# Attention and expert block on one core: later expert rows gathered into areas of their own, and the last conv norm's root split around the first step's queries and keys

## The chip, the core and the metric

The kernel runs on one core of a Trainium2 chip. The metric is device time in microseconds (us), lower is better. The core has five engines with a queue each: PE (TensorE, matmul), DVE (VectorE), ACT (ScalarE), POOL (GpSimd) and SP (SyncE, which only issues transfers). They meet through semaphores alone.

## What is computed

```python
x  = L0_attn_x                                   # 4 x 1024 x 128
xn = layernorm(x)                                # no gain, eps 1e-5
# attention branch
h = xn -> grouped conv (5 taps, 4 channels out of 1) -> gelu -> grouped conv back -> + xn
h = layernorm(h, ln0)                            # the "conv norm"
for i in range(4):                               # 4 layers, each on 4 batches: 16 steps
    q = gelu(h @ Wq + bq) + 0.21;  k = gelu(h @ Wk + bk) + 0.21;  v = h @ Wv + bv
    z = 1 / (q . mean(k) + 1e-6)                 # per head, 16 heads of 8
    out = (rope(q) @ (rope(k)^T v / n)) * z
    h = layernorm(out + h, lnA)
attn = layernorm(gelu(h @ W1 + b1) @ W2 + b2 + h, ln2)
# mixture-of-experts branch
shared = silu(xn @ sg) * (xn @ su) @ sd
scores = sigmoid(xn @ gate) + bias               # 64 experts in 8 groups, best 4 groups kept
topk_w, topk_i = top 6 of the kept scores; topk_w /= sum
routed = sum over the 6 experts e of  topk_w * (silu(xn @ eg[e]) * (xn @ eu[e])) @ ed[e]
return x + attn + shared + routed
```

## The kernel before, in words

There are 4096 tokens, as 32 tiles of 128 (TILES), 8 tiles to a batch (BT). All data is f32. A *half-batch* is 4 tiles, 512 tokens (CT, HALF); there are 8 of them (XCHUNKS).

**Stages.** The kernel loads x and normalizes it; routes the tokens and runs the convolutions and the shared expert; runs steps 0 to 4 of the attention (a step is one layer of one batch, 16 in all; `attention(0, EXPERTS_AT)`); runs the routed experts over two parts of 40 chunks (`pipeline`); runs steps 5 to 15; and ends with the feed-forward layer, its norm, and the sum that is stored.

**Routed experts.** The routing gives each token and each of its 6 choices (K) a row address. Tokens are in two parts (PARTS, 16 tiles each, TP), and each part in two groups of 8 tiles (GROUPS is 4, TG8 is 8). POOL *scatters*: for each choice k and group g it copies the weights of that choice beside the rows (line 489), waits for the copy (`weights_put`), and issues 8 indirect transfers, one a tile, into `rows_in` (line 493). Before the copy of k > 0 it waits until the group's transfers of k - 1 have landed (`scattered[g]`), since they read the column that is overwritten. SP loads the rows chunk by chunk (line 431; for part 1 only after `scatters_done(1)`), PE turns them (line 1487) and multiplies them (lines 1495 and 1514), DVE weights them (line 899), and SP stores them to `rows_out` (line 435). When a part's rows are all stored, POOL *gathers* (line 507): for each choice k, each group and each tile one indirect transfer fetches 128 rows into `routed`. Choice 0 is a plain write; choices 1 to 5 are added to what lies there by the transfer itself (`compute_op=ALU.add`), and so each waits for the landing of the one before it in its group. That makes 96 gathers a part, 192 in all, and the last of them are issued while the last stage runs. `routed` lies over the first normalized input (`xn_r`), whose last readers are the scatters.

**The arena.** One SBUF region of 16384 columns holds the expert weights until the experts are through. In the last stage it holds the hidden values (`fh`, 4096 columns), two pairs of 512-column buffers (`hb`, `ft`) and a gain (`ln2g_b`), 6272 columns together.

**The order on DVE around the first change.** DVE's instructions are in the order in which they are written. After the routing of part 1: the statistics of the convolved batches 2 and 3 (`conv_stats`); `conv_scale(False)`, which aggregates them (line 751) and finds the inverse root of 16 variances, by a shift and three Newton steps (`root_step`, lines 531, 533 and 535, each behind a drain), and then the scaled mean (line 762); a memset of `shift_m` (line 861); a wait for the routing table's store (`te_out`); then `attention(0, 5)`, whose first step does `key_mean(0)` (lines 769 and 771), `queries(0)` (787 and 788) and `keys(0)` (two halves of 798, 799 and 800). PE's first product of step 0's keys and values (line 1355) needs `keys(0)`. `key_mean` is needed by line 1375, `shift_m` by line 1383, and the conv norm's result (`stats_ready`) by ACT's `normalized(2)` (line 957), which is written behind step 1's projections.

**The last stage on DVE** (lines 910 to 944). For half-batches 0 to 5 in pairs (j, j+1), and then 6 and 7 one by one: `add_routed` adds the gathered rows to the sum (line 913; it waits for all 6 choices of the group), `ffn_stats` takes the statistics of the feed-forward result in PSUM (line 918, waits for PE's `ffn_down(j)`, lines 1431 and 1432), `scale_of` the inverse root (lines 547 and 521 to 535, its number of instructions the same for a pair or for one), `ffn_norm` normalizes and adds (lines 922 and 928). SP stores each half-batch then. PE's `ffn_down(j)` for j of 4 or more waits for `f2_read` of j - 4, set in `ffn_norm`.

```python
for p in range(PARTS):
    for r in range(RB):
        pool.wait_ge(rows_out[r], 16 * LOOPS * (p + 1))
    for k in range(K):
        for g in (2 * p, 2 * p + 1):
            if k:
                pool.wait_ge(gathered[g], 16 * TG8 * k)
```

## Time and profile before

| what | us |
|---|---|
| median of 3 runs | 718.32 |
| lowest and highest | 715.32, 719.92 |
| the profiled execution, its own time | 722.01 |
| its span in the profile | 720.20 |

The span is from the first to the last instruction of the profiled execution. The mean granted TensorE clock in it is 0.962 of full speed. A row of the timeline gives the start in us from the span's start, the duration in us, the engine, the line of the kernel, the operation with its tiles, and in brackets how long the engine was idle before it and what ended that ("issue": nothing that the profile shows). A row of groups gives count, busy us, mean ns of one, and idle time before them.

### The profile page before, as it was taken

What the parts mean: (1) busy time and instruction counts of PE and PEld (TensorE: products, weight loads), DVE (VectorE), ACT (ScalarE), POOL (GpSimd) and SP (SyncE); (2) the same over time, 40 slices, a digit from 0 to 9 for tenths busy, and PEclk for the clock granted to TensorE, in tenths of its full rate; (3) what the DMA queues carried; (4) which work ended last, traced back from release to release, by engine and by line L of the source; (5) the groups of instructions that cost most, each with busy time, mean ns of one, the idle gap of its engine ahead of it and who ended that gap; (6) DMA issues with size and microseconds to landing.
All of it is one profiled execution on the core that took longest, in us unless ns stands there. A gap on an engine that the chain in (4) does not pass through costs nothing.

```text
span 720.2 us, 15629 instructions
## 1 busy us (share of the span) xinstructions
PE 642.2 (89%) x4566; PEld 513.8 (71%) x4569; DVE 500.0 (69%) x1754; ACT 370.1 (51%) x766; POOL 495.8 (69%) x417
## 2 busy tenths in 40 slices
PE   0799878959999699999999999799999999999992
PEld 0743443327777599999999998577777777767772
DVE  5998579873787566666676766277878787853667
ACT  0654345434555365555555555255666555568330
POOL 1040677775777777775178888888877888888870
PEclk9979998988999899999999999899999999999997
DMA  9999999588111378988789997222222232323441
GB/s 290 216 129 392 178 338 393 176 288 344 50 51 50 107 238 267 270 267 250 230 262 245 256 246 197 40 36 36 35 48 41 35 37 34 38 35 37 66 75 47
DMA packets 71913, 114.68 MB, mean 159 GB/s; under 512 B 10675, under 2 KB 42805, under 8 KB 68917
## 3 DMA queue, kind: packets, MB, share of 16 engines
q1 hardware_dynamic: 41652, 88.76, 40.8%
q0 software_dynamic: 30208, 25.29, 19.0%
q8 instruction: 25, 0.41, 0.3%
q14 instruction: 28, 0.22, 0.1%
HBM read 55.02 MB, written 58.98 MB: 158 GB/s over the span
## 4 chain that ended last, share of the span: by engine, by line
PE 76%; DVE 9%; ACT 7%; DMA 3%; issue 2%; DVEq 1%; SPq 1%; ACTq 0%
PE bank L1514 10%; PE bank L1495 10%; PE bank L1355 8%; PE bank L1340 5%; PE bank L1487 5%; PE bank L1409 5%; PE bank L1185 5%; PE bank L1410 4%; PE bank L1419 4%; PE bank L1247 3%; PE bank L1431 3%; PE bank L1219 3%; PE bank L1503 2%; DMA arena<-x_pairs 2%; PE bank L1395 2%
## 5 line engine op out<-in xcount | busy, mean ns | idle before, releaser
L507 POOL DMA_INDIRECT xn_r<-rows_out,addr x192 | 285.0, 1484 | 78.1 <-issue 58.2
L493 POOL DMA_INDIRECT rows_in<-xn_r,addr x192 | 193.6, 1008 | 58.0 <-issue 51.3
L1495 PE MATMUL bank<-arena,u 128*128 x640 | 84.7, 275 | 0.3 <-ACT u L1142 0.3
L1514 PE MATMUL bank<-arena,u 128*128 x640 | 84.6, 275 | 0.0
L1495 PEld LDWEIGHTS bank<-arena,u 128*128 128x128 f32 x640 | 77.8, 192 | 0.6 <-issue 0.6
L1514 PEld LDWEIGHTS bank<-arena,u 128*128 128x128 f32 x640 | 77.8, 192 | 0.3 <-issue 0.2
L1142 ACT ACTIVATE u<-bank 128x512 f32<-128x512 f32 x80 | 47.6, 597 | 58.8 <-PE bank L1487 58.8
L1355 PE MATMUL bank<-u 128*128 128x130 f32 x512 | 65.3, 289 | 11.9 <-DVE u L800 11.9
L874 DVE TENSOR_TENSOR u<-u,bank 128x256 f32<-128x256 f32 x80 | 33.8, 422 | 59.0 <-ACT u L1150 57.5
L1355 PEld LDWEIGHTS bank<-u 128*128 128x128 f32 x512 | 63.7, 205 | 12.4 <-DVE u L800 12.4
L957 ACT ACTIVATE u<-u,nmr,rstd_r 128x128 f32<-128x128 f32 x160 | 63.5, 482 | 1.8 <-DVEq L763 1.6
L1340 PE MATMUL bank<-h_fm,w 128*128 128x512 f32 x128 | 61.2, 600 | 1.6 <-ACT u L1048 1.6
L1409 PE MATMUL bank<-w,u 128*128 128x128 f32 x256 | 53.7, 293 | 5.9 <-ACT w L1080 5.9
L899 DVE TENSOR_TENSOR u<-bank,row_w 128x512 f32<-128x512 f32 x80 | 55.4, 692 | 1.1 <-issue 0.4
L1410 PE MATMUL bank<-w,u 128*128 128x128 f32 x256 | 51.8, 285 | 0.0
L1487 PE MATMUL bank<-cst,u 128*128 128x128 f32 x320 | 47.9, 273 | 1.2 <-ACT h_fm L974 1.2
L974 ACT ACTIVATE h_fm<-bank,cols 128x512 f32<-128x512 f32 x40 | 31.1, 784 | 33.4 <-PE bank L1219 33.4
L1409 PEld LDWEIGHTS bank<-w,u 128*128 128x128 f32 x256 | 41.2, 202 | 9.0 <-ACT w L1080 9.0
L1150 ACT ACTIVATE u<-bank 128x256 f32<-128x256 f32 x80 | 30.6, 383 | 24.1 <-PE bank L1495 24.1
L1410 PEld LDWEIGHTS bank<-w,u 128*128 128x128 f32 x256 | 41.2, 203 | 0.0
L1185 PE MATMUL bank<-arena 96*128 96x512 f32 x64 | 37.1, 720 | 2.8 <-ACT w L982 1.9
L1487 PEld LDWEIGHTS bank<-cst,u 128*128 128x128 f32 x320 | 37.6, 142 | 1.4 <-issue 1.4
(177 smaller groups left out, 1198.1 us busy)
## 6 DMA issues: line engine op xcount, KB each, us to landing
rows_in<-arena SPq DMA_DIRECT2D x20, 1032.0 KB, 23.2
u<-rows_in SPq DMA_DIRECT2D x80, 258.0 KB
rows_out<-u SPq DMA_DIRECT2D x80, 256.0 KB
arena<-in_wgu SPq DMA_DIRECT2D x1, 4096.0 KB, 16.9
arena<-in_wed SPq DMA_DIRECT2D x1, 4096.0 KB, 27.6
arena<-x_pairs SPq DMA_DIRECT2D x16, 255.5 KB
rows_in<-xn_r,addr POOLq DMA_INDIRECT x192
xn_r<-rows_out,addr POOLq DMA_INDIRECT x192, 3.3
```

The source lines that it names most:

```text
L493: pool.indirect_dma_start(xs[p][:, :], bass.IndirectOffsetOnAxis(addr[:, q:q + 1].bitcast(U32), 0), xn_w[:, t, :], None).then_inc(scattere ...
L507: pool.indirect_dma_start(routed[:, t, :], None, ys[p][:, :], bass.IndirectOffsetOnAxis(addr[:, q:q + 1].bitcast(U32), 0), compute_op=ALU. ...
L899: dve.tensor_tensor(yo[r].rearrange("p (t f) -> p t f", f=H), bank[6 + b][:, :].rearrange("p (t f) -> p t f", f=H), row_w[:, r, :].unsquee ...
L957: ins = act.activation(xh[:, t, :], src[:, t, :], ACT.Identity, bias=nmr[:, r, t:t + 1], scale=rstd_r[:, r, t:t + 1])
L1185: pe.matmul(bank[g % 2][:, :], w1c[0:K6, g, :], x6[0:K6, b % 2, g, :], start=True, stop=True).then_inc(c1_ps, 1)
L1340: pe.matmul(bank[hf][:, :], wqkv[:, l, m, :], h_fm[:, b * N + hf * HALF:b * N + (hf + 1) * HALF], start=True, stop=True).then_inc(qk_ps, 1)
L1355: ins = pe.matmul(bank[3][:, 0:H + 2], part[:, t * P:(t + 1) * P], ht[r][:, t, :], start=(t == 0 and k == 0), stop=(t == BT - 1 and k == 1))
L1409: pe.matmul(o, qc[r][:, s:s + P], kva[:, :], start=True, stop=False)
L1410: ins = pe.matmul(o, qs[r][:, s:s + P], kvb[:, :], start=False, stop=True)
L1487: ins = pe.transpose(bank[b][:, t * P:(t + 1) * P], xg[r][:, t, 0:H], ident)
L1495: ins = pe.matmul(bank[2 + b][:, t * P:(t + 1) * P], xT[b][:, t * P:(t + 1) * P], wgu_sb[:, bass.ds(expert(r, t), 1), :].rearrange("p a v ...
L1514: ins = pe.matmul(bank[6 + b][:, t * P:(t + 1) * P], hT[b][:, t * P:(t + 1) * P], wed_sb[:, bass.ds(expert(r, t), 1), :].rearrange("p a v ...
```

## The change

It has four edits.

1. **Scatters** (POOL). The copy of the next group's weights is written ahead of the last of the present group's 8 scatters, instead of behind it. The wait for `scattered` goes with the copy.
2. **Gathers of part 1** (POOL). Group 2 is gathered as a whole and then group 3, instead of both in turn for each choice. Choice 0 is a plain write to `routed` (counted by a new semaphore, `placed`), choices 1 to 4 are plain writes into four areas of 2048 columns each that the arena has free (`spare`), and choice 5 is added by its transfer to `routed`. Part 0 is gathered as before.
3. **The last stage** (DVE). A new function, `sum_areas`, adds the four areas and the result to `routed` for one group, by four additions of 1024 elements a partition with three drains between and one behind. It is called for group 2 ahead of half-batch 0, and for group 3 between `ffn_stats` of half-batch 2 and `add_routed` of half-batch 3. Half-batches 4 and 5 are handled one by one, as 6 and 7 are.
4. **The conv norm's root** (DVE). `conv_scale(False)` is cut in two: the first part ends with the second Newton step; then come `queries(0)` and `keys(0)`, then `key_mean(0)`, the third Newton step with the scaled mean, and the memset of `shift_m`.

```diff
--- before.py
+++ after.py
@@ -200,7 +200,8 @@
         shs0, shs1, shh0, shh1 = carve(tmp, [HALF] * 4)
         shs, shh = [shs0, shs1], [shh0, shh1]
 
-        fh_r, hb0, hb1, ft0, ft1, ln2g_b = carve(arena, [2 * MUL * HALF] + [HALF] * 4 + [H])
+        fh_r, hb0, hb1, ft0, ft1, ln2g_b, *spare = carve(arena, [2 * MUL * HALF] + [HALF] * 4 + [H] + [TP * H] * (K - 2))
+        spare = [v.rearrange("p (t f) -> p t f", f=H) for v in spare]
         routed = xn_r[:, 0:T].rearrange("p (t f) -> p t f", f=H)
         fh = fh_r.rearrange("p (b j m) -> p b j m", b=2, j=MUL)
         hb, ft = [hb0, hb1], [v.rearrange("p (t f) -> p t f", f=H) for v in (ft0, ft1)]
@@ -293,6 +294,7 @@
         down_ps = sem("down_ps")
         rows_ready = sem("rows_ready")
         rows_out = [sem(f"rows_out{r}") for r in range(RB)]
+        placed = [sem(f"placed{g}") for g in range(GROUPS)]
         gathered = [sem(f"gathered{g}") for g in range(GROUPS)]
         weights_put = sem("weights_put")
         row_w_kept = sem("row_w_kept")
@@ -478,35 +480,56 @@
 
 
 
+            def put_weights(p, k, g):
+
+                lo, hi = g * TG8, (g + 1) * TG8
+                if k:
+                    pool.wait_ge(scattered[g], 16 * TG8 * k)
+                pool.tensor_copy(xn_w[:, lo:hi, H], wk[:, lo:hi, k]).then_inc(weights_put, 1)
+
             for p in range(PARTS):
                 pool.wait_ge(addr_ready, p + 1)
                 pool.wait_ge(rows_zero[p], 16 * NFILL)
-                for k in range(K):
-                    for g in (2 * p, 2 * p + 1):
-                        lo, hi = g * TG8, (g + 1) * TG8
-                        if k:
-                            pool.wait_ge(scattered[g], 16 * TG8 * k)
-                        pool.tensor_copy(xn_w[:, lo:hi, H], wk[:, lo:hi, k]).then_inc(weights_put, 1)
-                        pool.wait_ge(weights_put, 2 * (p * K + k) + g % 2 + 1)
-                        for t in range(lo, hi):
-                            q = t * K + k
-                            pool.indirect_dma_start(xs[p][:, :], bass.IndirectOffsetOnAxis(addr[:, q:q + 1].bitcast(U32), 0),
-                                                    xn_w[:, t, :], None).then_inc(scattered[g], 16)
+                order = [(k, g) for k in range(K) for g in (2 * p, 2 * p + 1)]
+                put_weights(p, *order[0])
+                for n, (k, g) in enumerate(order):
+                    pool.wait_ge(weights_put, p * len(order) + n + 1)
+                    for t in range(g * TG8, (g + 1) * TG8):
+                        if t == (g + 1) * TG8 - 1 and n + 1 < len(order):
+                            put_weights(p, *order[n + 1])
+                        q = t * K + k
+                        pool.indirect_dma_start(xs[p][:, :], bass.IndirectOffsetOnAxis(addr[:, q:q + 1].bitcast(U32), 0),
+                                                xn_w[:, t, :], None).then_inc(scattered[g], 16)
             for g in range(GROUPS):
                 pool.wait_ge(scattered[g], 16 * TG8 * K)
 
-            for p in range(PARTS):
-                for r in range(RB):
-                    pool.wait_ge(rows_out[r], 16 * LOOPS * (p + 1))
-                for k in range(K):
-                    for g in (2 * p, 2 * p + 1):
-                        if k:
-                            pool.wait_ge(gathered[g], 16 * TG8 * k)
-                        for t in range(g * TG8, (g + 1) * TG8):
-                            q = t * K + k
-                            pool.indirect_dma_start(routed[:, t, :], None, ys[p][:, :],
-                                                    bass.IndirectOffsetOnAxis(addr[:, q:q + 1].bitcast(U32), 0),
-                                                    compute_op=ALU.add if k else ALU.bypass).then_inc(gathered[g], 16)
+            def gather(p, t, k, dst, add, done):
+
+                q = t * K + k
+                pool.indirect_dma_start(dst, None, ys[p][:, :], bass.IndirectOffsetOnAxis(addr[:, q:q + 1].bitcast(U32), 0),
+                                        compute_op=ALU.add if add else ALU.bypass).then_inc(done, 16)
+
+            for r in range(RB):
+                pool.wait_ge(rows_out[r], 16 * LOOPS)
+            for k in range(K):
+                for g in range(GROUPS // PARTS):
+                    if k:
+                        pool.wait_ge(gathered[g], 16 * TG8 * k)
+                    for t in range(g * TG8, (g + 1) * TG8):
+                        gather(0, t, k, routed[:, t, :], k, gathered[g])
+
+            for r in range(RB):
+                pool.wait_ge(rows_out[r], 16 * LOOPS * PARTS)
+            for g in range(GROUPS // PARTS, GROUPS):
+                tiles = range(g * TG8, (g + 1) * TG8)
+                for t in tiles:
+                    gather(1, t, 0, routed[:, t, :], False, placed[g])
+                for k in range(1, K - 1):
+                    for t in tiles:
+                        gather(1, t, k, spare[k - 1][:, t - TP, :], False, gathered[g])
+                pool.wait_ge(placed[g], 16 * TG8)
+                for t in tiles:
+                    gather(1, t, K - 1, routed[:, t, :], True, gathered[g])
 
 
         @block.vector
@@ -746,6 +769,11 @@
 
             def conv_scale(first):
 
+                conv_root_start(first)
+                conv_root_end(first)
+
+            def conv_root_start(first):
+
                 dve.drain()
                 for t in range(2 * BT):
                     dve.bn_aggr(mv[:, t, :], stats[:, t, :])
@@ -754,6 +782,9 @@
                 dve.drain()
                 root_start(2 * BT, EPS_LN, rstd2)
                 root_step(2 * BT, rstd2)
+
+            def conv_root_end(first):
+
                 root_step(2 * BT, rstd2)
                 if first:
                     shared_step(4)
@@ -835,11 +866,17 @@
                     if n > n0:
                         key_values(n - 1)
                     if n < n1:
-                        key_mean(n)
-                        if n == 0:
+                        if n:
+                            key_mean(n)
+                        else:
                             dve.wait_ge(tables_in, 16)
                         queries(n)
                         keys(n)
+                    if n == 0:
+                        key_mean(n)
+                        conv_root_end(False)
+                        dve.memset(shift_m, SHIFT)
+                        dve.drain().then_inc(shift_ready, 1)
                     if n > n0:
                         attended(n - 1)
                 if n1 % 2 == 0:
@@ -857,9 +894,7 @@
             route(1)
             for b in (2, 3):
                 conv_stats(b)
-            conv_scale(False)
-            dve.memset(shift_m, SHIFT)
-            dve.drain().then_inc(shift_ready, 1)
+            conv_root_start(False)
             dve.wait_ge(te_out, 16 * PARTS)
             attention(0, EXPERTS_AT)
 
@@ -908,9 +943,26 @@
             attention(EXPERTS_AT, STEPS)
 
             def add_routed(j):
-                dve.wait_ge(gathered[j * GROUPS // XCHUNKS], 16 * TG8 * K)
+                g = j * GROUPS // XCHUNKS
+                if g < GROUPS // PARTS:
+                    dve.wait_ge(gathered[g], 16 * TG8 * K)
+                else:
+                    dve.wait_ge(gathered[g], 16 * TG8 * (K - 1))
                 dst = x_tm[:, j * CT:(j + 1) * CT, :]
                 dve.tensor_tensor(dst, dst, routed[:, j * CT:(j + 1) * CT, :], ALU.add)
+
+            def sum_areas(g):
+
+                here = slice(g * TG8 - TP, (g + 1) * TG8 - TP)
+                dve.wait_ge(gathered[g], 16 * TG8 * (K - 1))
+                dve.tensor_tensor(spare[0][:, here, :], spare[0][:, here, :], spare[1][:, here, :], ALU.add)
+                dve.tensor_tensor(spare[2][:, here, :], spare[2][:, here, :], spare[3][:, here, :], ALU.add)
+                dve.drain()
+                dve.tensor_tensor(spare[0][:, here, :], spare[0][:, here, :], spare[2][:, here, :], ALU.add)
+                dve.drain()
+                dst = routed[:, g * TG8:(g + 1) * TG8, :]
+                dve.tensor_tensor(dst, dst, spare[0][:, here, :], ALU.add)
+                dve.drain()
 
             def ffn_stats(j, at):
                 dve.wait_ge(f2_ps, j + 1)
@@ -929,15 +981,18 @@
                 ins.then_inc(sum_ready, 1)
 
             dve.wait_ge(ln2_in, 16)
-            for j in range(0, XCHUNKS - 2, 2):
+            sum_areas(GROUPS // PARTS)
+            for j in range(0, XCHUNKS // 2, 2):
                 add_routed(j)
                 ffn_stats(j, 0)
+                if j:
+                    sum_areas(GROUPS - 1)
                 add_routed(j + 1)
                 ffn_stats(j + 1, CT)
                 scale_of(2 * CT, EPS_LN, rstd2)
                 ffn_norm(j, 0)
                 ffn_norm(j + 1, CT)
-            for j in range(XCHUNKS - 2, XCHUNKS):
+            for j in range(XCHUNKS // 2, XCHUNKS):
                 add_routed(j)
                 ffn_stats(j, 0)
                 scale_of(CT, EPS_LN, rstd2)
```

## Rows read from the trace of the kernel before

**Rows 1.** Page, part 4: chain that ended last, shares by engine

```profile
PE 76%; DVE 9%; ACT 7%; DMA 3%; issue 2%; DVEq 1%; SPq 1%; ACTq 0%
```

**Rows 2.** Timeline of DVE, 155 to 158 us

```profile
155.27 0.18 DVE L535 SCALAR_TENSOR_TENSOR rstd_r<-nw_t,rstd_r 128x16 f32<-128x16 f32 x1
...
156.27 0.18 DVE L762 SCALAR_TENSOR_TENSOR nmr<-mv,rstd_r 128x16 f32<-128x16 f32 x1
...
157.33 0.25 DVE L771 SCALAR_TENSOR_TENSOR kb<-cst,kacc,kbt 128x32 f32<-128x32 f32 x1
157.77 1.23 DVE L787 SCALAR_TENSOR_TENSOR u<-u,xn_fm 128x1024 f32<-128x1024 f32 x1 [0.20 <-issue]
```

**Rows 3.** Timeline of PE: step 0's first product of keys and values

```profile
162.71 6.19 PE L1355 MATMUL bank<-u 128*128 128x130 f32 x32 [7.67 <-DVE u L800]
```

**Rows 4.** Timeline of ACT, 153 to 180 us

```profile
153.64 0.69 ACT L1054 ACTIVATE u<-bank,cols 128x512 f32<-128x512 f32 x1 [0.17 <-PE bank L1340]
...
176.69 3.17 ACT L957 ACTIVATE u<-u,nmr,rstd_r 128x128 f32<-128x128 f32 x8
```

**Rows 5.** Timeline of SP's queue, 130 to 150 us

```profile
144.40 0.22 SPq L406 DMA_DIRECT2D te_row<-tile_expert  x1
```

**Rows 6.** Windows: busy PE PEld DVE ACT POOL, PEclk, DMA share, GB/s

```profile
156.00:158.00 2.00, 0.00 (x0) 0.00 (x0) 1.25 (x6) 0.00 (x0) 1.39 (x3) 0.84 0.82 332
...
167.00:168.00 1.00, 1.00 (x8) 1.00 (x8) 0.00 (x0) 0.00 (x0) 0.69 (x2) 0.71 1.29 545
```

**Rows 7.** Groups of POOL, 211.4 to 337 us; its timeline, 179 us

```profile
L493 POOL DMA_INDIRECT rows_in<-xn_r,addr x97 | 94.5, 974 | 29.3 <-issue 25.9 <-POOL xn_r L489 3.3
...
179.00 0.20 POOL L489 COPY xn_r<-wk 128x8 f32<-128x8 f32 x1 [3.94 <-DMA rows_in<-xn_r,addr]
```

**Rows 8.** Timelines: SP's first load of part 1; PE turns its rows

```profile
338.96 0.33 SPq L431 DMA_DIRECT2D u<-rows_in  x1
...
347.60 0.60 PE L1487 MATMUL bank<-cst,u 128*128 128x128 f32 x4
```

**Rows 9.** Timeline of DVE in the last stage

```profile
645.21 0.69 DVE L913 TENSOR_TENSOR x_tm<-x_tm,xn_r 128x512 f32<-128x512 f32 x1 [0.18 <-issue]
...
660.01 0.89 DVE L918 BATCH_NORM_STATS2 stats<-bank 128x6 f32<-128x128 f32 x4 [7.54 <-PE bank L1432]
...
670.57 0.68 DVE L913 TENSOR_TENSOR x_tm<-x_tm,xn_r 128x512 f32<-128x512 f32 x1
677.18 0.89 DVE L918 BATCH_NORM_STATS2 stats<-bank 128x6 f32<-128x128 f32 x4 [5.93 <-PE bank L1432]
...
686.38 0.69 DVE L913 TENSOR_TENSOR x_tm<-x_tm,xn_r 128x512 f32<-128x512 f32 x1
...
702.69 0.68 DVE L913 TENSOR_TENSOR x_tm<-x_tm,xn_r 128x512 f32<-128x512 f32 x1
...
709.88 0.68 DVE L913 TENSOR_TENSOR x_tm<-x_tm,xn_r 128x512 f32<-128x512 f32 x1
```

**Rows 10.** Timeline of PE: the last product of half-batch 6

```profile
701.20 0.39 PE L1432 MATMUL bank<-cst,arena 128*128 128x128 f32 x2
```

**Rows 11.** All groups: a sum of two 1024-element operands on DVE

```profile
L635 DVE TENSOR_TENSOR u<-u 128x1024 f32<-128x1024 f32 x2 | 2.5, 1226 | 0.1
```

**Rows 12.** Timeline of POOL: part 1's gathers 1, 17, 96; their landings

```profile
527.46 0.98 POOL L507 DMA_INDIRECT xn_r<-rows_out,addr  x1 [0.30 <-issue]
...
548.69 1.57 POOL L507 DMA_INDIRECT xn_r<-rows_out,addr  x1 [0.30 <-issue]
...
698.01 1.54 POOL L507 DMA_INDIRECT xn_r<-rows_out,addr  x1 [0.30 <-issue]
...
DMA to landing us min/median/max: 2.4/3.3/4.8
```

**Rows 13.** Timelines of POOL and DVE: a gather beside sums of the attention

```profile
453.92 2.40 POOL L507 DMA_INDIRECT xn_r<-rows_out,addr  x1 [0.30 <-issue]
...
454.82 1.22 DVE L788 SCALAR_TENSOR_TENSOR u<-u,xn_fm 128x1024 f32<-128x1024 f32 x1
```

## The prediction, made before the changed kernel was built or run

> **What bounds the kernel now.** I read the page first: by its chain of waits PE carries 76% of the span and DVE 9% [rows 1]. So an edit pays only where PE stands idle for the engine that it speeds up, or where DVE carries the end. I looked for both in the timelines.
>
> The first place is the start of the attention. PE ends its step-0 transposes and then has nothing to do for 7.67 us, until DVE's last key write lets line 1355 start at 162.71 [rows 3]. On DVE the conv norm's second Newton step ends at 155.27 + 0.18 = 155.45 [rows 2], and the queries start only at 157.77: between them lie the third step, the scaled mean (ends 156.45), the memset, and the key mean (ends 157.58) [rows 2].
>
> The second place is the end. PE's half-batch 6 is through at 701.20 + 0.22 or so [rows 10], but DVE starts that half-batch's sum only at 702.69 and runs alone from there [rows 9]. In the timeline a pair takes 686.38 - 677.18 = 9.20 us from its second statistics on, and a single one 709.88 - 702.69 = 7.19 us in all [rows 9]. The pair 4, 5 can't begin its root before the statistics of 5, so its work for 4 lies idle meanwhile.
>
> POOL is third: its last gather is issued at 698.01 [rows 12], only 4.7 us ahead of the sum at 702.69 that needs it [rows 9]; with a median landing of 3.3 us [rows 12] it is there at 701.3. It does not bind, but only by 1.4 us.
>
> **Edit 4, the root.** Step-0 queries no longer stand behind the work between 155.45 and 157.77. What they still wait for is ready: ACT's last query half ends at 153.64 + 0.69 = 154.33 [rows 4], and the routing table whose store `te_out` counts is read back from 144.40 [rows 5], so the store had landed. The step from L771's end to the queries, with its waits, took 157.77 - 157.58 = 0.19 [rows 2]; I give as much between the second Newton step and the queries: start at 155.64. The gain is 157.77 - 155.64 = 2.1 us, between 1.9 (one wait more) and 2.3 (none seen). Queries and keys are unchanged, and PE starts at 160.6.
>
> The moved work is not lost; what is late next? `key_mean`, 0.6 us, now ends some 0.8 us behind the keys, at about 161.3; its reader, line 1375, stands behind the 6.19 us of line 1355 [rows 3], thus at 166.8 or later. The Newton step, the scaled mean and the memset follow until about 162.8; their reader on ACT starts at 176.69 [rows 4], 174.6 with the shift. No transfer is moved. The cover is 5 us and 11 us; without it the 2.1 us would come back.
>
> The clock: in 156 to 158 the mean granted clock is 0.84, in 167 to 168 it is 0.71 [rows 6]. With the two levels of 1.0 (2.4 GHz) and 0.5 (1.2 GHz) that puts the fall at 157.36, 2.3 us into PE's idleness, and the rise at 167.58, 4.87 us after it restarted. Half of the 4.87, 2.4 us, is what the low level costs. A stop of 5.6 us is still far longer than 2.3, so I expect the fall again. If the rise comes as long after the restart, nothing changes; if it comes at the same 167.58, PE is 2.1 us longer at the low level and 1.05 us of the gain goes; if the clock never falls, 2.4 us are added. I take 0.
>
> From 162.71 to the experts the chain runs through PE, and so through the experts and steps 5 to 15. The 2.1 us carry through.
>
> **Edit 1, the scatters.** Of POOL's idle time in part 1, 3.3 us in 12 are before the scatter behind a copy, 0.28 each [rows 7]; with the copy's 0.2 that is about 0.2 more than the 0.30 that any scatter waits. If the early copy hides all of it, 22 boundaries save 4.4 us of POOL; if none, 0. Where the wait for `scattered` is real (3.94 us at 179.00 [rows 7]) the eighth scatter now stands behind it: 1.27 us more (0.97 and 0.30). None of it is on the path: SP can load part 1's first rows at 338.96, and PE turns them at 347.60, 8.6 us later [rows 8]. With the experts 2.1 us earlier and the scatters 1.3 us later at worst, 5.2 us are left for the load. It took at most 8.6, so at worst PE waits 3.4 us; I take 0, since nothing waited.
>
> **Edit 2, the gathers.** Part 1's first 16 plain gathers took 548.69 - 527.46 = 21.2 us, 1.33 each; the 80 added ones 699.55 - 548.69 = 150.9, 1.89 each [rows 12]. Now 80 are plain and 16 added: 106.2 + 30.2 = 136.3 us, ending at 663.8 and landed at 665.6, instead of 701.3. Group 2 alone is complete near 598. That by itself moves nothing: the sum at 702.69 was not held [rows 9]. It is cover for edit 3.
>
> **Edit 3, the areas and the last stage.** An addition of 1024 elements takes 1.23 us [rows 11]; four with their drains, the first two overlapped, about 5.05 us, twice. The first call, at 645.21, ends at 650.3; the sum and statistics of half-batch 0 follow, and DVE has 7.54 us idle before 660.01 [rows 9]. Free. The second call stands where DVE has 5.93 us idle: the sum of half-batch 3 was issued at 670.57 and the statistics at 677.18 [rows 9]. It runs 670.57 to 675.6, the sum to 676.3: 0.9 us are left. Free, but barely; were the idle time gone, each call would cost its 5.05 us. Its operands landed at 665.6, 5 us before.
>
> Unpairing 4 and 5: from 686.38 DVE needs four singles, 4 x 7.19 = 28.8, and ends half-batch 7's at 715.1, against 709.88 + 7.19 = 717.1 before [rows 9]. PE's results are in time: half-batch 6's statistics at 686.38 + 2 x 7.19 + 0.6 = 701.4 meet PE's 701.4 [rows 10]. Gain 1.9 us, bounds 1.5 and 2.1.
>
> **A rule weighed.** A gather beside a DVE operation with two SBUF inputs took 2.40 us, where its neighbours take 1.54 [rows 12, 13]. The Trainium skill (SBUF — State Buffer, "SBUF: two separate sides") says that VectorE and GpSimd share one port pair, locked for a whole instruction, so that POOL's descriptors aren't written meanwhile. By that the first `sum_areas` (5.05 us beside group 3's gathers) puts their landing from 665.6 to 670.7; by the row's 0.86 a pair of operations, to 667.3. Either is ahead of 671.5, where waiting begins to cost. The row agrees in kind; it is why the rival below has more than a trifle.
>
> **Sum.** -2.1 (edit 4), 0 (edits 1 and 2), -1.9 (edit 3): -4.0 us, a span of 716.2 for 720.2, and 718.0 for the profiled execution's 722.01. That one is 3.7 us above the median, so on the median of 718.32 the forecast is 714.3 us, 0.6% faster. A measurement of this kernel tells about 1% (7.2 us) from no change.
>
> **Rivals.**
> - *One of the gains does not arrive:* 716.3. Either the clock takes part of the root's 2.1 (1.05, above) and the experts wait for part 1's rows by as much, or the second `sum_areas` overruns its 0.9 us and eats the 1.9. For it: both covers are thin. Against: each is in the rows.
> - *The gathers bound the ordinary runs:* 712.0 down to 709.6. They end 1.4 us before their reader in an execution that is 3.7 us slower than the median. If the 3.7 us lie on PE behind the start of the gathers, the old kernel was held by POOL for 3.7 - 1.4 = 2.3 us in its ordinary runs, and the areas free that: 712.0. A clock that doesn't fall in the shorter stop gives 2.4 more, 709.6. For it: POOL's pace is its own. Against: a profile may stretch POOL as well.
> - *The areas come too late, slower than before:* the second `sum_areas` waits for all of group 3, early in the last stage, where the old kernel asked for it at 702.69. If the 64 changed gathers cost as much as added ones, they land at 701.3, the sum of half-batch 3 moves by 30 us, and DVE's remaining 38 us run behind it: 744. It decides from a landing at 671.5, and harm sets in from there us for us; the 4.0 us are gone at 675.5, that is, if a plain gather cost 1.33 + 9.9/64 = 1.48. For it: long runs of plain gathers without a wait, the lock above. Against: 16 in a row went at 1.33 [rows 12].
>
> **Chances.** Forecast (712.8 to 715.8) 0.55; one gain missing 0.17; gathers bound or clock kept 0.21; areas too late 0.07. Faster by over 1% needs less than 711.1, half of the third case: 0.12. Slower by over 1% is nearly all of the last: 0.06. Within 1%: 0.82. The range, 710.8 to 718.4, leaves out the lowest end of the third case and the last one.
>
> **What would show it.** Right: on DVE the queries follow the second Newton step by about 0.2 us, with no third step between; PE's stop before line 1355 is 5.6 us, not 7.67; ACT's line 957 does not wait; the last gather is issued near 660; DVE waits for no gather in the last stage, and still idles about 1 us before half-batch 3's statistics; four singles of 7.2 us close it. Wrong: a wait of DVE for a transfer ahead of the first addition of the second call; PE idle between 251 and 445; a stop before line 1355 above 6.5 us.

## The result, and the profile after

The changed kernel takes 714.71 us (median of 20 runs, the lowest 711.53), the kernel before 719.75 beside it: a ratio of 0.9932 with a 95% interval of 0.9914 to 0.9950, that is 4.9 us less, between 3.6 and 6.2. One run of 3616 us is a disturbed one; it is left out of the ratio, and without it the median is 714.32. The forecast was 714.3 us and 4.0 us less. The profiled execution took 714.32 us with a span of 712.5.

The shares of the chain of waits in the page, part 4 (beside [rows 1]):

```profile
PE 76%; DVE 12%; ACT 6%; issue 2%; DVEq 2%; DMA 1%; SPq 0%; ACTq 0%
```

PE carries as much as before. DVE's share is larger because it now carries the end from 671 us on, where it was PE until 690.

**The root.** The timeline of DVE from the root to the conv norm's end (beside [rows 2]), and that of PE behind its stop (beside [rows 3]). In PE's brackets stands how long it was idle.

```profile
152.05 0.17 DVE L558 SCALAR_TENSOR_TENSOR rstd_r<-nw_t,rstd_r 128x16 f32<-128x16 f32 x1
152.19 1.22 DVE L818 SCALAR_TENSOR_TENSOR u<-u,xn_fm 128x1024 f32<-128x1024 f32 x1
...
157.31 0.25 DVE L802 SCALAR_TENSOR_TENSOR kb<-cst,kacc,kbt 128x32 f32<-128x32 f32 x1
157.74 0.18 DVE L554 SCALAR_TENSOR_TENSOR nw_t<-rstd_r 128x16 f32<-128x16 f32 x1 [0.17 <-issue]
...
159.25 0.17 DVE L793 SCALAR_TENSOR_TENSOR nmr<-mv,rstd_r 128x16 f32<-128x16 f32 x1
```

```profile
157.12 6.81 PE L1410 MATMUL bank<-u 128*128 128x130 f32 x32 [4.56 <-DVE u L831]
163.77 0.60 PE L1260 MATMUL bank<-cst,h_fm 128*128 128x128 f32 x4
164.30 0.64 PE L1430 MATMUL bank<-u,kb 128*32 128x256 f32 x8
```

The queries begin at 152.19, right behind the Newton step that ends at 152.05 + 0.17. Between the key mean (157.31) and the scaled mean (159.25) there are two Newton steps, not one: the first at 157.74, the second from 158.50. (Each Newton step is three instructions.) The root is therefore cut behind its *first* Newton step, where the description of the change and the prediction both put the cut behind the second. The diff says so: `conv_root_start` has one `root_step`, and two stand in `conv_root_end`. I had read it wrong. PE's stop is 4.56 us instead of 7.67, and the key mean's reader, line 1430, starts at 164.30 without a wait, 6.7 us after the key mean is done. ACT's `normalized` doesn't wait for the scaled mean either (its row is line 957 in [rows 4]):

```profile
171.73 3.17 ACT L1012 ACTIVATE u<-u,nmr,rstd_r 128x128 f32<-128x128 f32 x8
```

**The gathers.** The timeline of POOL: the first gather of part 1, the beginning of group 3's added ones, and the last (beside [rows 12]).

```profile
522.30 0.98 POOL L509 DMA_INDIRECT xn_r<-rows_out,addr  x1 [0.30 <-issue]
...
638.43 0.94 POOL L509 DMA_INDIRECT arena<-rows_out,addr  x1 [0.30 <-issue]
639.68 1.51 POOL L509 DMA_INDIRECT arena<-rows_out,addr  x1 [0.30 <-issue]
641.49 0.94 POOL L509 DMA_INDIRECT arena<-rows_out,addr  x1 [0.30 <-issue]
642.74 1.59 POOL L509 DMA_INDIRECT xn_r<-rows_out,addr  x1 [0.31 <-issue]
...
655.79 1.54 POOL L509 DMA_INDIRECT xn_r<-rows_out,addr  x1 [0.30 <-issue]
```

A plain gather costs POOL 0.94 + 0.30 us, an added one 1.54 + 0.30. The 96 take 655.79 + 1.54 - 522.30 = 135.0 us, where before they took 172.1 from [rows 12].

**The last stage.** The timeline of DVE (beside [rows 9]); the brackets say that it waited for PE.

```profile
639.15 1.23 DVE L958 TENSOR_TENSOR arena<-arena 128x1024 f32<-128x1024 f32 x1 [0.18 <-issue]
...
644.18 0.69 DVE L952 TENSOR_TENSOR x_tm<-x_tm,xn_r 128x512 f32<-128x512 f32 x1
...
653.95 0.89 DVE L970 BATCH_NORM_STATS2 stats<-bank 128x6 f32<-128x128 f32 x4 [7.54 <-PE bank L1487]
...
664.50 1.21 DVE L958 TENSOR_TENSOR arena<-arena 128x1024 f32<-128x1024 f32 x1
...
669.52 0.69 DVE L952 TENSOR_TENSOR x_tm<-x_tm,xn_r 128x512 f32<-128x512 f32 x1
671.12 0.89 DVE L970 BATCH_NORM_STATS2 stats<-bank 128x6 f32<-128x128 f32 x4 [0.91 <-PE bank L1487]
...
676.10 1.13 DVE L974 SCALAR_TENSOR_TENSOR arena<-bank,mv,arena 128x128 f32<-128x128 f32 x4 [0.44 <-issue]
...
680.64 0.68 DVE L952 TENSOR_TENSOR x_tm<-x_tm,xn_r 128x512 f32<-128x512 f32 x1
...
687.83 0.68 DVE L952 TENSOR_TENSOR x_tm<-x_tm,xn_r 128x512 f32<-128x512 f32 x1
695.02 0.69 DVE L952 TENSOR_TENSOR x_tm<-x_tm,xn_r 128x512 f32<-128x512 f32 x1
702.54 0.68 DVE L952 TENSOR_TENSOR x_tm<-x_tm,xn_r 128x512 f32<-128x512 f32 x1
```

Each call of `sum_areas` takes 5.03 us (639.15 to 644.18). The idle time before half-batch 1's statistics is 7.54 us as before, and that before half-batch 3's has shrunk from 5.93 to 0.91. Those statistics come 6.06 us earlier than before (677.18 to 671.12), and the stage's first DVE work 6.06 us earlier too (645.21 to 639.15): the eight additions cost the end nothing. DVE waits for no gather.

**Where the profiles' 7.7 us come from.** The spans are 720.2 and 712.5. Of the difference, 2.5 us were there before the change's first place: PE's clock in the first 60 us was 1.00 of full speed here and 0.91 before. The shorter stop brings 7.67 - 4.56 = 3.1. PE's low clock behind it takes 0.6 back (6.81 us for line 1410, 6.19 before). Between there and the last stage lie 1.1 us more; in 632 to 634 the clock was 0.50 before and is 1.00 here. In the last stage 1.6 us go. The first and the fourth lie outside the edits, and there as in the third it is the granted clock that differs; that the third differs between two executions of one kernel too is shown below. What the change itself brings in this profile is 3.1 + 1.6 = 4.7, inside the 3.6 to 6.2 of the medians. The 3.1 did not arrive whole in every execution: the second trace of the same kernel, further down, lost 4.2 us in the expert stage.

### The profile page after: what moved, and what is told of

Read it like the earlier page. It is cut to its first block, busy times and chain, and to the rows that moved or that the text cites. A ratio compares the mean times of both kernels' runs of the same rounds, so it can differ in the third digit from the quotient of the medians.

```text
span 712.5 us, 15670 instructions
## 1 busy us (share of the span) xinstructions
PE 641.9 (90%) x4568; PEld 514.0 (72%) x4569; DVE 512.9 (72%) x1774; ACT 370.1 (52%) x766; POOL 458.7 (64%) x417
## 4 chain that ended last, share of the span: by engine, by line
PE 76%; DVE 12%; ACT 6%; issue 2%; DVEq 2%; DMA 1%; SPq 0%; ACTq 0%
PE bank L1569 10%; PE bank L1550 10%; PE bank L1410 8%; PE bank L1395 5%; PE bank L1542 5%; PE bank L1240 5%; PE bank L1464 5%; PE bank L1465 4%; PE bank L1302 3%; PE bank L1474 3%; PE bank L1558 2%; PE bank L1274 2%; PE bank L1486 2%; PE bank L1450 2%; ACT u L1103 2%
## 5 line engine op out<-in xcount | busy, mean ns | idle before, releaser
L509 POOL DMA_INDIRECT xn_r<-rows_out,addr x128 | 181.5, 1418 | 55.1 <-issue 38.7
L509 POOL DMA_INDIRECT arena<-rows_out,addr x64 | 65.8, 1029 | 19.5 <-issue 19.5
L1464 PE MATMUL bank<-w,u 128*128 128x128 f32 x256 | 52.8, 289 | 5.9 <-ACT w L1135 5.9
L1465 PE MATMUL bank<-w,u 128*128 128x128 f32 x256 | 51.0, 282 | 0.0
L1029 ACT ACTIVATE h_fm<-bank,cols 128x512 f32<-128x512 f32 x40 | 31.1, 784 | 31.4 <-PE bank L1274 31.4
L1464 PEld LDWEIGHTS bank<-w,u 128*128 128x128 f32 x256 | 40.4, 199 | 9.0 <-ACT w L1135 9.0
L1465 PEld LDWEIGHTS bank<-w,u 128*128 128x128 f32 x256 | 40.4, 199 | 0.0
```

The source lines that it names most:

```text
L509: pool.indirect_dma_start(dst, None, ys[p][:, :], bass.IndirectOffsetOnAxis(addr[:, q:q + 1].bitcast(U32), 0), compute_op=ALU.add if add e ...
L1464: pe.matmul(o, qc[r][:, s:s + P], kva[:, :], start=True, stop=False)
L1465: ins = pe.matmul(o, qs[r][:, s:s + P], kvb[:, :], start=False, stop=True)
```

## The experiments

Each kernel was timed in five rounds beside the kernel before. A median with so many runs is good for some 2 us here, and single edits are worth about as much, so the traces must tell most of it.

| kernel | us | ratio to before, 95% |
|---|---|---|
| root_only | 717.45 | 0.9978 (0.9949 to 1.0006) |
| root_cut2 | 717.77 | 0.9982 (0.9953 to 1.0010) |
| tail_only | 715.72 | 0.9962 (0.9928 to 0.9996) |
| unpair_only | 718.14 | 0.9979 (0.9952 to 1.0006) |
| areas_only | 718.72 | 0.9980 (0.9953 to 1.0007) |
| areas_paired | 716.97 | 0.9969 (0.9942 to 0.9995) |
| sum_twice | 719.46 | 1.0005 (0.9979 to 1.0030) |
| after_again | 714.67 | 0.9944 (0.9915 to 0.9972) |
| keys_first_0 | 716.40 | 0.9962 (0.9934 to 0.9989) |
| keys_first_0_5 | 712.48 | 0.9908 (0.9873 to 0.9943) |
| keys_split | 712.46 | 0.9903 (0.9867 to 0.9939) |

**The root alone, at either place.** root_only is the kernel before with edit 4. root_cut2 is root_only with the cut where the prediction thought it was:

```diff
 root_start(2 * BT, EPS_LN, rstd2)
 root_step(2 * BT, rstd2)
+root_step(2 * BT, rstd2)
 
 def conv_root_end(first):
 
-    root_step(2 * BT, rstd2)
```

> The kernel before with edit 4 alone: the root is cut behind the FIRST Newton step, as the changed kernel has it. Theory (the stop before the first key product is shortened one for one, and the clock takes a part back): PE's stop before line 1355's product falls from 7.67 to about 4.6 us, the half-clock stretch behind it stays at 5 to 6 us, and the kernel is 2.3 to 3.1 us faster than before. Rival (the shift is swallowed by the expert stage or the clock): under 1 us faster. Rival (the whole 5 us of the change come from here): 4 us or more faster.

> The kernel before with the root cut behind the SECOND Newton step, the cut that the prediction priced. Theory: PE's stop is 0.75 to 0.85 us longer than with the cut behind the first step, near 5.4 us, and the kernel is about 2.1 us faster than before, less what the clock takes (1.5 to 2.3). Rival (the number of steps ahead of the queries does not matter, ACT's query half is what they wait for): the same stop as root_only, 4.6 us.

The timeline of PE, root_only and then root_cut2:

```profile
156.95 5.25 PE L1367 MATMUL bank<-u 128*128 128x130 f32 x32 [4.55 <-DVE u L808]
```

```profile
161.22 5.49 PE L1367 MATMUL bank<-u 128*128 128x130 f32 x32 [5.30 <-DVE u L808]
```

The stop is 4.55 us, and 5.30 with one Newton step more ahead of the queries. A step is 0.75 us on this path, and the rest of the edit is worth 7.67 - 5.30 = 2.4, where the prediction had 2.1: its 0.19 us between the Newton step and the queries isn't there. The medians (0.9978 and 0.9982) don't tell either kernel from the one before. In root_only's last stage there is something new, on the timelines of POOL and DVE:

```profile
692.68 1.54 POOL L507 DMA_INDIRECT xn_r<-rows_out,addr  x1 [0.30 <-issue]
```

```profile
681.50 0.69 DVE L925 TENSOR_TENSOR x_tm<-x_tm,xn_r 128x512 f32<-128x512 f32 x1 [3.02 <-DMA xn_r<-rows_out,addr]
...
695.94 0.69 DVE L925 TENSOR_TENSOR x_tm<-x_tm,xn_r 128x512 f32<-128x512 f32 x1 [1.69 <-DMA xn_r<-rows_out,addr]
```

DVE waits for gathers. The first 3.02 us cost nothing, since DVE is idle again right behind them for PE (1.36 us, ahead of the statistics at 684.94), but the 1.69 lie in the tail, in which DVE works alone. root_cut2 waits 1.46 and 0.21 in the same two places.

This is not a price of the root, though it looks like one. POOL issues its 192 gathers with 0.30 us between one and the next, and the first of them waits until the experts' rows of part 0 are stored. So the root, which lies ahead of that, moves the gathers and their readers alike. The timeline of POOL, before and root_only:

```profile
356.36 0.97 POOL L507 DMA_INDIRECT xn_r<-rows_out,addr  x1 [19.89 <-DMA rows_out<-u]
```

```profile
350.64 0.97 POOL L507 DMA_INDIRECT xn_r<-rows_out,addr  x1 [16.86 <-DMA rows_out<-u]
```

From there to the last gather it is 341.7 us before (698.01 - 356.36) and 342.0 in root_only (692.68 - 350.64). From there to the moment at which DVE asks for half-batch 6's rows it is 346.3 us before (702.69), 343.6 in root_only (695.94 - 1.69 - 350.64) and 344.4 in root_cut2 (699.10 - 0.21 - 354.48). These two executions were 1.9 to 2.7 us quicker *behind* the start of the gathers. PE's clock at 632 to 634 us is 0.50 in the trace before and 1.00 in these two. unpair_only and areas_only, without the root, have the low clock there as the kernel before has; tail_only, without the root too, does not.

**Edits 1 to 3 without the root.** tail_only is the changed kernel with edit 4 undone:

```diff
-conv_root_start(False)
+conv_scale(False)
+dve.memset(shift_m, SHIFT)
+dve.drain().then_inc(shift_ready, 1)
```

> Edits 1, 2 and 3 without edit 4. Theory: the last stage is 1.9 us shorter from its first sum to its end, and the kernel 1.9 us faster than before, up to 3 where the old one was held by its gathers. Rival (the areas and their additions cost what the unpairing gives): 0 within 0.5 us. DVE waits for no gather in the last stage.

The timeline of PE:

```profile
159.62 5.26 PE L1406 MATMUL bank<-u 128*128 128x130 f32 x32 [7.62 <-DVE u L831]
```

The stop is back at 7.62 us, so nothing else in the change touches it. PE waits nowhere in the expert stage. The last stage is that of the changed kernel, with 0.88 us idle before half-batch 3's statistics and singles 7.2 us apart.

**The unpairing, with and without the areas.** unpair_only is the kernel before, with 4 and 5 handled singly. areas_paired is the changed kernel with 4 and 5 as a pair again. areas_only has edits 1 and 2 and the sums, paired, and no edit 4.

```diff
-for j in range(0, XCHUNKS - 2, 2):
+for j in range(0, XCHUNKS // 2, 2):
...
-for j in range(XCHUNKS - 2, XCHUNKS):
+for j in range(XCHUNKS // 2, XCHUNKS):
```

> The kernel before with half-batches 4 and 5 handled one by one and nothing else; the gathers stay as they were. Theory (the old gathers are 1.4 us off the bound): the sum of half-batch 6 is asked for 1.9 us earlier and waits for its gathers about 0.5 us, so 1.4 us faster where the profile is like the one before, less in executions that are quicker ahead of it. Rival (gathers never bind): 1.9 us faster with no wait, so the areas were not needed. Rival (gathers already bound the ordinary runs): 0, with a wait of 2 us or more.

> The changed kernel with half-batches 4 and 5 handled as a pair again; root, scatters and areas stay. It differs from root_only only in how part 1's rows are gathered and summed. Theory (the old gathers hold the kernel once PE is quicker ahead of them): no wait of DVE for a gather in the last stage, where root_only had 3.0 and 1.7 us; 2 us faster than root_only in the median and about 2 us slower than the changed kernel: ratio to before about 0.995 to 0.996. Rival (the gathers' waits in root_only are an accident of its profile): no faster than root_only, 0.998. Rival (the areas alone carry the change, unpairing is worth nothing): as the changed kernel, 0.993.

> The kernel before with edits 1 and 2 and the two calls of sum_areas, but with half-batches 4 and 5 as a pair and without edit 4. Nothing is shorter on DVE or PE; only POOL's gathers end 38 us sooner. Theory (the old gathers held its ordinary executions now and then, by 0 to 3 us): 0.5 to 1.5 us faster than before, ratio 0.998 to 0.999, with no wait for a gather in the last stage. Rival (they never held it): 1.000. Rival (they held it always): 0.996.

The timeline of DVE in unpair_only:

```profile
701.00 0.69 DVE L913 TENSOR_TENSOR x_tm<-x_tm,xn_r 128x512 f32<-128x512 f32 x1 [0.30 <-DMA xn_r<-rows_out,addr]
```

The unpairing works without the areas, but then meets the old gathers: DVE waits 0.30 us for group 3's last. The two traces with the areas and the pair show no wait for a transfer in the last stage, and DVE is idle 4.7 us behind the pair's first statistics, for PE. From DVE's first work in the last stage to the end of the span it is 75.0 us before (720.2 - 645.21), 74.6 in areas_paired (715.4 - 640.84), 74.5 in areas_only (718.6 - 644.15), 73.5 in unpair_only (718.5 - 644.96) and 73.4 in the changed kernel. So beside the areas the pair costs 1.2 us. The other 0.4 come with the areas; why is not shown. By its time (0.9969) areas_paired can't be told from root_only (0.9978), so the theory in its expectation, that the old gathers held the kernel once the root had made PE quicker, is not borne out. It lies 2.3 us above the changed kernel's 714.7, but its trace has another loss, which is shown under "Keys ahead of queries". areas_only, by the traces worth 0.5 us, came out at a ratio of 0.998 with an interval that holds 1: not settled by its time.

**A third sum.** sum_twice has four more additions behind the second `sum_areas`, on an area that nobody reads again:

```diff
 if j:
     sum_areas(GROUPS - 1)
+    for _ in range(4):
+        dve.tensor_tensor(spare[2][:, here, :], spare[2][:, here, :], spare[3][:, here, :], ALU.add)
+        dve.drain()
```

> The changed kernel with four more additions of 1024 elements, each with a drain, behind the second call of sum_areas; their result is read by nobody. About 5.2 us of DVE work more at that place. Theory (0.9 us of cover are left there, all else is on the path): DVE's idle time ahead of the statistics of half-batch 3 goes to zero and the kernel is 5.2 - 0.9 = 4.3 us slower than the changed kernel, ratio to before about 0.999. Rival (DVE has more room behind it, since the singles wait for PE): 2 us slower or less.

The timeline of DVE, and a row of its groups:

```profile
674.76 0.69 DVE L952 TENSOR_TENSOR x_tm<-x_tm,xn_r 128x512 f32<-128x512 f32 x1
```

```profile
L992 DVE TENSOR_TENSOR arena<-arena 128x1024 f32<-128x1024 f32 x4 | 4.9, 1226 | 0.3
```

From half-batch 2's sum to half-batch 4's it is 21.73 us (663.15 to 684.88) where the changed kernel has 680.64 - 663.10 = 17.54: 4.2 us more for 5.2 us of additions, so 0.9 to 1.0 was cover and the rest is paid in full. The time says the same: 719.46 against some 714.7.

**Keys ahead of queries.** PE's first product needs the keys alone, and the queries' 2.3 us still stood before them. keys_first_0 changes the order in step 0, keys_first_0_5 in step 5 too (the first after the experts, where PE stops for 4.26 us):

```diff
-queries(n)
-keys(n)
+if n in (0, EXPERTS_AT):
+    keys(n)
+    queries(n)
+else:
+    queries(n)
+    keys(n)
```

> The changed kernel with keys(0) ahead of queries(0) in step 0. PE's first product needs the keys alone; the queries take 2.3 us on DVE. Theory: PE's stop falls from 4.56 to about 2.3 us, and the product starts 2.3 us earlier; if the clock then stays at its high level the 32 matmuls take 3.6 us instead of 6.8 and the gain is near 5 us, if it falls all the same about 2 us. Rival (ACT's copies or PE's transposes of the keys come as late as the queries' end): under 0.5 us.

> The changed kernel with keys ahead of queries in step 0 and in step 5, the first behind the experts, where PE stops for 4.26 us for the same reason. Theory: both stops shrink by 2.3 us and the clock stays high behind each, 8 to 10 us faster than the changed kernel, less what the last stage then waits for group 3's gathers, which the second gain does not move (they had about 6 us of room). Rival (the clock falls anyway): 4 to 5 us faster.

The timeline of PE in keys_first_0, then in keys_first_0_5 at both places:

```profile
154.51 3.84 PE L1414 MATMUL bank<-u 128*128 128x130 f32 x32 [2.26 <-DVE u L831]
```

```profile
158.89 5.49 PE L1414 MATMUL bank<-u 128*128 128x130 f32 x32 [2.24 <-DVE u L831]
...
454.50 3.84 PE L1414 MATMUL bank<-u 128*128 128x130 f32 x32 [2.22 <-DVE u L831]
```

Every such stop shrinks to 2.2 us. In step 0 the product took 3.84 us in one kernel and 5.49 in the other, so the clock is no settled gain.

keys_first_0 was expected 2 us or more faster than the changed kernel, and at 716.40 it is not faster at all. Its trace says where the gain went. PE waits for part 1's first rows, at the first turn behind part 0's last chunk. SP may load these rows only when POOL's scatters of part 1 have landed. The timeline of PE in keys_first_0, of PE in areas_paired, and of SP and PE in after_again, which is the changed kernel itself once more:

```profile
339.16 1.11 PE L1546 MATMUL bank<-cst,u 128*128 128x128 f32 x4 [4.88 <-DMA u<-rows_in]
```

```profile
340.50 1.12 PE L1542 MATMUL bank<-cst,u 128*128 128x128 f32 x4 [5.07 <-DMA u<-rows_in]
```

```profile
334.93 0.33 SPq L433 DMA_DIRECT2D u<-rows_in  x1
337.98 0.66 PE L1542 MATMUL bank<-cst,u 128*128 128x128 f32 x4 [1.45 <-DMA u<-rows_in]
```

The whole loss is larger than the wait. From the experts' first turn to the start of step 5's first product it is 208.1 us in each of the four traces without edit 4 (before, unpair_only, areas_only, tail_only). With edit 4 it is 208.1 in the changed kernel's first trace, 208.5 in sum_twice, 208.8 in root_cut2, 209.6 in root_only, 212.3 in after_again, 215.8 in areas_paired and 215.6 in keys_first_0: 0 to 7.7 us lost. In after_again PE's clock is 0.50 from 340 to 342 behind the wait. keys_first_0_5 (a wait of 0.99 us) and keys_split (1.30) lose some too. Without edit 4 the same first turn waits for no rows.

In keys_first_0_5 a new wait stands ahead of the second call of `sum_areas`, on the timeline of DVE:

```profile
664.40 1.23 DVE L962 TENSOR_TENSOR arena<-arena 128x1024 f32<-128x1024 f32 x1 [2.34 <-DMA xn_r<-rows_out,addr]
```

This is the prediction's third rival beginning: the call asks for all of group 3 although its first three additions don't need choice 5. From half-batch 2's sum to 4's it is 18.97 us for 17.54, a loss of 1.4. keys_split counts choice 5 apart and waits for it only ahead of the fourth addition:

```diff
-gather(1, t, K - 1, routed[:, t, :], True, gathered[g])
+gather(1, t, K - 1, routed[:, t, :], True, placed[g])
...
-dve.wait_ge(gathered[g], 16 * TG8 * (K - 1))
+dve.wait_ge(gathered[g], 16 * TG8 * (K - 2))
...
 dst = routed[:, g * TG8:(g + 1) * TG8, :]
+dve.wait_ge(placed[g], 2 * 16 * TG8)
```

> keys_first_0_5 with choice 5's transfers counted by another semaphore, so that sum_areas adds the four areas as soon as these have landed, and waits for choice 5 only ahead of its last addition. Theory (in keys_first_0_5 DVE waits 2.3 us for all of group 3 at the first addition, and the statistics of half-batch 3 come 1.6 us late): the wait is gone or under 0.5 us, and the kernel is 1 to 2 us faster than keys_first_0_5, ratio to before near 0.988. Rival (the wait only moves to the last addition): no gain.

> The changed kernel itself, unaltered, beside the next two on one chip. All theories: 0.993 of before (0.991 to 0.995), the time measured first.

The timeline of DVE in keys_split, at the same call:

```profile
663.82 1.21 DVE L962 TENSOR_TENSOR arena<-arena 128x1024 f32<-128x1024 f32 x1
...
670.40 0.89 DVE L975 BATCH_NORM_STATS2 stats<-bank 128x6 f32<-128x128 f32 x4 [0.86 <-PE bank L1492]
```

The wait is gone, half-batch 3's statistics wait for PE again (0.86 us), and the stretch is 17.51 us again. The time does not show it: 712.46 against 712.48, where 1 to 2 us were expected. keys_first_0_5 was expected 8 to 10 us faster than the changed kernel, or 4 to 5 if the clock fell, and came out 2.2 faster. Both kernels beat the one before by nearly 1%, and the changed one by 2.2 us at the median; keys_split and after_again ran beside each other and their intervals overlap slightly (0.9867 to 0.9939, and 0.9915 to 0.9972). In after_again the product behind the stop of 4.37 us took 5.24 us, not 6.81.

## Why the prediction came close, and what in it was wrong

**Edit 4 missed its size: the step "between the second Newton step and the queries".** The prediction took the queries to start behind the second Newton step and summed 2.1 us. They start behind the first. That takes 0.75 us more off the path, as root_cut2 beside root_only shows, and the rest of the edit was 2.4 rather than 2.1: 3.1 us measured, outside the bounds of 1.9 to 2.3. The rest held up to the experts: the queries wait for nothing else, and the key mean's reader and ACT's line wait for nothing.

**The clock, taken as 0, was right for a reason not given.** The low level came again behind every stop of 4.4 us or more in step 0, and the product took 5.24 to 6.81 us, with no relation to the stop: 6.19, 5.26, 6.00 and 5.91 behind 7.6 to 7.7 us (mean 5.8), 6.81, 5.24, 5.25, 5.47 and 6.36 behind 4.4 to 4.6 (mean 5.8). Neither of the two bounds (the rise at a fixed distance from the restart, or at a fixed time) describes that. In the mean nothing is taken and nothing given.

**Edit 1's "I take 0", and with it "the 2.1 us carry through", held in the first trace and not in the second.** In the profile of the changed kernel PE is busy 194.96 of the 195 us from 250 to 445, and SP's first load of part 1 comes at 336.76, before at 338.96 [rows 8]. The prediction's sign of being wrong, PE idle between 251 and 445, is absent there and present in after_again.

```profile
250.00:445.00 195.00, 194.96 (x1740) 193.32 (x1739) 129.60 (x317) 107.87 (x238) 142.57 (x132) 1.00 0.88 251
```

The cover was thinner than the prediction had it. The first turn of part 1's rows in the kernel before is not the row at 347.60 but the one ahead of it. In after_again the turn that waited was due 337.98 - 1.45 - 241.80 = 94.7 us behind the experts' first turn, and in the kernel before the experts' first turn is at 250.52, so the one sought is at 345.2. The timeline of PE before:

```profile
345.16 0.60 PE L1487 MATMUL bank<-cst,u 128*128 128x128 f32 x4
```

From SP's issue to the turn that waits for it, the load takes 337.98 - 334.93 = 3.05 us. So the cover before was 345.16 - 338.96 - 3.05 = 3.2 us, where the prediction had 8.6 for load and rest, and edit 4 takes 3.1 of it: POOL's scatters begin at 75.9 us, long before the root, and edit 4 does not move them. The first trace of the changed kernel has 0.6 us left (340.45 - 336.76 - 3.05), and after_again lacks 1.45. Edit 1 could have helped here, but brought little: from one copy of weights to the next it is 10.19 us instead of 10.31 where nothing waits ((323.93 - 293.37) / 3, before (326.18 - 295.26) / 3), so 0.12 us each where the prediction allowed 0.2.

**Edit 2: the pace was right, and "that by itself moves nothing" only for an execution like the one before.** Predicted were 136.3 us of gathers, and they took 135.0. The 1.4 us of slack are used up by whatever makes the readers earlier and leaves the gathers where they are. Edit 3's singles do that, and unpair_only waits 0.30 us. A clock that stays up at 632 does it too, as root_only shows. Edit 4 does not. In no trace with the areas does DVE wait for a gather behind the second call of `sum_areas`.

**Edit 3's -1.9 was 1.6.** From half-batch 4's sum to the last addition, row to row, the stage takes 29.2 us (680.64 to 709.81) where it took 31.1 (686.38 to 717.50), 1.95 less. A pause of 0.44 us ahead of line 974, for which the trace has no reason, leaves 1.6; it stands in each trace of the changed kernel, so 1.6 is the gain. Edit 3 was right within its bounds. The cover of the second call was priced at 0.9 and is 0.91, and sum_twice shows that what goes beyond it is paid in full.

**The rule weighed.** By rows, the first `sum_areas` could put off the gathers beside it by 0.86 us a pair of operations. The gather at 639.68 took 1.51 us instead of 0.94, and those at 642.74 and 644.63 took 1.59 and 1.67 instead of 1.54: 0.8 us in all. The Trainium skill (SBUF — State Buffer, "SBUF: two separate sides") has the port pair locked for a whole instruction. That the two disturb each other agrees with these rows; by blocking throughout the 5 us POOL would have lost 5, and it lost 0.8. The sums put their own operands off by less than the call's spare time.

**The rivals.** "One gain does not arrive" did not come in the first trace, and the cover of 0.9 us held. The other way that it named, the experts waiting for part 1's rows, came in after_again, where 4.2 us are lost against 3.1 gained. How often it comes is not known: the ratios of root_only (0.9978, so 1.6 us), and of the changed kernel (0.9932 and 0.9944) against tail_only (0.9962), so 1.3 to 2.2 us, fit a gain that arrives in part, but the intervals don't settle it. "Areas too late" did not come here, and began in keys_first_0_5 once PE was 4 us quicker. "The gathers bound the ordinary runs" is settled only in part. Its condition, that the trace before was slow on PE behind the start of the gathers, is borne out: the traces of root_only and root_cut2 are 1.9 to 2.7 us quicker there and wait 1.69 and 0.21 us in the tail. That is less than the rival's 2.3. No second trace of the kernel before shows whether it waits as well. The clock, the rival's other half, did not stay up. The median came out 4.9 us lower where 4.0 were forecast; the root's extra 1.0 us is of that size, but the interval (3.6 to 6.2) could not tell it alone. That the time itself came within 0.4 us of the forecast is luck: the kernel before measured 719.75 this time, 1.4 above the median from which the forecast started, and that made up for the larger gain.

## What to carry to other kernels

Where an engine stands idle for a serial chain on another, move out of the chain what its first reader doesn't need, and count the moved instructions in the code, not in the description: each small one was a quarter of a microsecond. Before adding up gains, ask of each other resource whether its work starts ahead of the gain or behind it. A gain ahead of its start moves both, and costs no slack, as the root and the gathers. A gain behind its start eats the slack one for one: POOL's scatters started ahead of the root, their cover was 3.2 us, and a gain of 3.1 used it up. And profile the changed kernel more than once: its first trace showed no wait there, its second did. Where a wait covers several operands, wait for the late one only at the operation that reads it.

## What of the hardware was unexpected

- After a stop of 2.2 us PE's clock sometimes stayed up and sometimes fell. In the windows of keys_first_0_5, with a stop of 2.24 us up to 158.89, it is at full speed until 160 and falls only while PE works again:

```profile
158.00:160.00 2.00, 1.11 (x10) 1.11 (x10) 2.00 (x5) 0.00 (x0) 1.70 (x2) 1.00 0.96 402
160.00:162.00 2.00, 2.00 (x13) 2.00 (x12) 1.70 (x4) 0.00 (x0) 1.70 (x2) 0.56 1.01 418
```

- The same 32 matmuls took from 5.24 to 6.81 us in two executions of the same kernel, both times behind a stop of about 4.5 us. The Trainium skill (TensorE: Matmul & The Clock Gate, "Part 1: The HAM clock gate (the "warmup" mystery)") calls the number of matmuls done at the low level variable from run to run, and the two rows agree.
- The same indirect transfer occupies POOL for 0.94 us when it writes and for 1.54 us when it adds, each with 0.30 us before the next.
